# A decoder block of two attentions and a mixture of experts: layer norm folded into the projections, one queue for loads, stores and transposes

## What was changed

In self-attention and before the router, x is no longer normalized ahead of the product. The mean is taken out of the weights' columns instead (each row of a projection's weights has its own mean subtracted), and the scale 1/std of each token is applied to the product: `shift` applies it with the bias to q and k, the eviction of v applies it to v, the split of q applies it in the cross-attention (whose k and v come from the context), and the router's logits have it in their addition. The bias of v goes through the output weights once and joins the output bias, which GpSimd adds to x (`add_bias`). The host hands over x also in turned form, which is loaded for each sequence; GpSimd makes its low part. The cross-attention's weights are turned by the host. SyncE issues the loads of x and context and the stores of the residual besides the transposing DMAs. The setup of weights and constants is spread over the first windows, and the loads and splits of the first expert's weights and rows are done in the first block. All written orders are new.

```diff
 PE_ORDER = order_of("""
-    c4.rows_b a1.project_v a2.weigh c4.turn_max_b c3.project_v c4.columns_b a2.turn_back a1.rows_a c4.weigh
-    a2.turn_o a1.turn_max_a c4.turn_back a2.project_out c4.turn_o a1.columns_a c3.rows_a a0.turn_x r5.turn
-    c4.project_out c3.turn_max_a r5.logits a1.rows_b c3.columns_a c2.turn_x r6.rank a0.project_qk
-    a1.turn_max_b c2.project_qk a1.columns_b
+    c3.turn_x r6.logits a1.project_v a2.turn_max_b r7.rank c4.rows_b a2.columns_b c3.project_qk c4.turn_max_b
+    a2.weigh c4.columns_b c3.project_v a2.turn_back c4.weigh a2.turn_o a1.rows_a c4.turn_back a0.project_qk
+    a1.turn_max_a c4.turn_o a2.project_out a1.columns_a c3.rows_a r5.turn c4.project_out c3.turn_max_a
+    a1.rows_b c3.columns_a
 """)
...
 SP_ORDER = order_of("""
-    c5.turn a2.turn
+    a0.load c5.keep c1.load a1.turn c3.turn
 """)
...
+def scattered_in(i):
+    g = GROUP_OF[i]
+    k = i - GROUP_END[g] - 1 + GROUPS[g]
+    return GROUP_END[g] + (k if GROUPS[g] == GROUPS[0] else k // 2)
...
+        def act_first(a, s_kept):
+            a.wait_ge(loaded[0], 16)
+            a.wait_ge(s_kept[0], 16 * 8)
+            a.activation(flat[0], w1_raw.rearrange("p j n -> p (j n)"), ACT.Copy).then_inc(split[0], 1)
...
             def turn_x():
-                after(e, v["xn"], b)
+                after(e, ev["a"]["x_out"], b)
...
-                    m = e.transpose(wk[0][:, j * P:(j + 1) * P], t["xn"][:, j * P:(j + 1) * P], ident[:])
+                    m = e.transpose(wk[0][:, j * P:(j + 1) * P], xb(b)[:, j * P:(j + 1) * P], ident[:])
...
-            def linear(dst, src, i0, n, bias):
+            def linear(dst, src, i0, n):
...
-                if bias:
-                    m = e.matmul(dst, ones_r[:], bias2[:, i0:i0 + n, :].rearrange("p a d -> p (a d)"),
-                                 start=False, stop=True)
...
-                if s == "a":
-                    m = e.matmul(dst, ones_r[:], bias2[:, 3, :], start=False, stop=True)
...
             def turn():
-                after(e, rv["xn"], b)
+                after(e, ev["c"]["x_out"], b)
...
             def split_x():
-                after(e, v["xT_ps"], b)
+                if s == "a":
+                    e.wait_ge(s_xT[b % 2], 16 * (b // 2 + 1))
+                else:
+                    after(e, v["xT_ps"], b)
...
-            def norm_apply():
-                reuse(e, v["xT_ps"], b)
-                ln_dve_apply(e, t, v, b, t["xn"][:])
+            def shift():
+                after(e, v["qk_ps"], b)
+                after(e, v["rstd"], b)
+                reuse(e, v["qk_lo"], b)
+                e.scalar_tensor_tensor(shifted[:].rearrange("p n d -> p (n d)"), wk[1], rstd(t, b),
+                                       qk_bias[:].rearrange("p n d -> p (n d)"), ALU.mult, ALU.add).then_inc(v["shifted"], 1)
...
+            def split_x():
+                after(e, v["xT_hi"], b)
+                e.tensor_tensor(t["xT_lo"][:, 0].rearrange("p j q -> p (j q)"), x_now[:, b % 2],
+                                t["xT_hi"][:, 0].bitcast(F32).rearrange("p j q -> p (j q)"),
+                                ALU.subtract).then_inc(v["xT_lo"], 1)
+
+            def add_bias():
...
+                e.tensor_tensor(xb(b), xb(b), out_bias[:], ALU.add).then_inc(v["biased"], 1)
...
+            def load():
...
+                buf, made, loads, src = (ctx_now, v["ctx_lo"], s_ctx, ctx) if s == "c" else (x_now, v["xT_lo"], s_xT, x_turned)
+                reuse(e, made, b - 1)
+                if b > 1:
+                    e.wait_ge(loads[b % 2], 16 * (b // 2))
+                e.dma_start(buf[:, b % 2], src[b]).then_inc(loads[b % 2], 16)
+
+            def keep():
+                after(e, v["x_out"], b)
+                e.dma_start(out[b * SEQ:(b + 1) * SEQ, :], xb(b)).then_inc(s_kept[b // 8], 16)
...
-            turns(sp, SP_ORDER, sp_layer, None)
-            sp.wait_ge(s_wT, 8)
-            load_first(sp)
-            sp.wait_ge(s_kept, 16 * BATCH)
+            turns(sp, SP_ORDER, sp_layer, None, ahead={("c", "keep", 24 + 2 * i): [lambda i=i: load_weights(sp, i)] for i in range(3)})
+            for g, m in enumerate(GROUPS):
+                sp.wait_ge(s_scat[g], m * TOPK * 16)
+            load_rows(sp)
...
+arrays = {... "x_turned": turned_context(given x) ...}          # on the host, as ctx before
+    for n in ("Wq", "Wk", "Wv", "Wo"):
+        arrays[f"in_L0_xattn_{n}"] = turned_weight(arrays[f"in_L0_xattn_{n}"])
```

More of the change, by code:

```diff
@@ L109 @@
 """)
 DVE_ORDER = order_of("""
[L111 to L115, removed]
+    a2.split_qk c5.turned_max_b c4.rotate a0.norm_stats r7.which_float a0.norm_aggr r8.rank_of a3.invert
@@ L116 @@
+    a3.normalize r8.limit c4.split_qk r8.place r6.norm_apply a2.max_a c5.invert c5.normalize a2.turned_max_a
+    a1.shift r7.one_hot a3.residual r7.chosen c3.norm_stats c4.max_a c3.norm_aggr r7.total c4.turned_max_a
+    c5.residual a2.max_b r5.norm_stats r6.logits r5.norm_aggr a2.turned_max_b c3.split_x r7.ranks r6.top
+    r6.which c4.max_b
 """)
 POOL_ORDER = order_of("""
-    r6.gap a0.norm r5.norm c2.split_ctx c2.norm r7.scatter r6.gates c2.rotate
+    a2.add_bias a1.split_x c3.norm a0.norm c3.split_ctx r8.scatter r7.gates r5.norm c3.rotate r6.gap
@@ L159, in build @@
[L159 to L165, removed]
+        s_scat = [whole.enter_context(nc.semaphore(f"rows{g}_scattered")) for g in range(len(GROUPS))]
@@ new lines, in build, with load_weights @@
+        s_rows = [whole.enter_context(nc.semaphore(f"rows{h}_loaded")) for h in range(2)]
+        split = [whole.enter_context(nc.semaphore(n)) for n in ("w1_high_ready", "w1_low_ready", "w2_high_ready", "w2_low_ready")]
+        s_b1t = whole.enter_context(nc.semaphore("b1_ready"))
+        def load_weights(sp, i):
+            s_w1, s_w2, s_b1, s_b2 = loaded
+            if i == 0:
+                sp.dma_start(w1_raw, W1[0].rearrange("(j c) n -> c j n", c=P)).then_inc(s_w1, 16)
+                sp.dma_start(b1_rows[:], b1.rearrange("e (m p) -> (e m) p", p=P)).then_inc(s_b1, 16)
+            elif i == 1:
+                sp.dma_start(w2_raw, W2[0].rearrange("(m c) n -> c m n", c=P)).then_inc(s_w2, 16)
+            else:
+                sp.dma_start(b2_t[:], b2.rearrange("(a e) d -> a e d", a=1).broadcast_to([P, EXPERTS, DIM])).then_inc(s_b2, 16)
@@ new lines, in load_rows, with act_second @@
+        def load_rows(sp):
+            for h in range(2):
+                start = h * (CAP // 2)
+                sp.dma_start(expert_rows[h][:], xg[start:start + CAP // 2, :].rearrange("(t p) d -> p t d", p=P)).then_inc(s_rows[h], 16)
+        def act_first(a, s_kept):
+            a.wait_ge(loaded[0], 16)
+            a.wait_ge(s_kept[0], 16 * 8)
+            a.activation(flat[0], w1_raw.rearrange("p j n -> p (j n)"), ACT.Copy).then_inc(split[0], 1)
+        def act_second(a, s_kept, s_b1T, b1_turned):
+            a.wait_ge(loaded[1], 16)
+            a.wait_ge(s_kept[2], 16 * 8)
+            a.activation(flat[2], w2_raw.rearrange("p m n -> p (m n)"), ACT.Copy).then_inc(split[2], 1)
+            a.wait_ge(s_b1T, 1)
+            a.activation(b1_t[:], b1_turned, ACT.Copy).then_inc(s_b1t, 1)
@@ new lines, in dve_first, with pe_first @@
+        def dve_first(d, s_kept):
+            d.wait_ge(split[0], 1)
+            d.wait_ge(s_kept[1], 16 * 8)
+            d.tensor_tensor(flat[1], w1_raw.rearrange("p j n -> p (j n)"), flat[0].bitcast(F32), ALU.subtract).then_inc(split[1], 1)
+        def pe_first(pe, bank, s_b1T):
+            pe.wait_ge(loaded[2], 16)
+            n = EXPERTS * HIDDEN // P
+            pe.transpose(bank[:, 0:n], b1_rows[:], ident[0:n, 0:n]).then_inc(s_b1T, 1)
+        attention(nc, x, x_turned, ctx, (wq, wk, wv, wp), (bq, bk, bv, bp), (Wq, Wk, Wv, Wo), Wr, br, rope_cos, rope_sin,
+                  xg, out, x_all, ident, w_raw, s_scat, expert_rows, load_weights, load_rows, act_first, act_second, dve_first, pe_first)
@@ L167, in attention @@
+        experts(nc, W1, W2, w1_raw, w2_raw, (w1_hi, w1_lo, w2_hi, w2_lo), b1_t, b2_t, expert_rows, loaded, s_rows, split, s_b1t,
+                xg, out, ident)
+def attention(nc, x, x_turned, ctx, w_self, b_self, w_cross, Wr, br, rope_cos, rope_sin, xg, out, x_all, ident,
+              w_raw_all, s_scat, expert_rows, load_weights, load_rows, act_first, act_second, dve_first, pe_first):
     with ExitStack() as es:
@@ L246, in attention @@
         s_zero, s_zeros = sem("rows_zeroed"), sem("zeros_ready")
-        s_kept = sem("residual_stored")
+        s_kept = [sem(f"residual{i}_stored") for i in range(4)]
+        s_b1T = sem("b1_turned")
         s_turned = {s: [sem(f"{s}_qk_turned{i}") for i in range(2)] for s in "ac"}
@@ L423, in project_out @@
                 for j in range(KT):
-                    m = e.matmul(dst, t["oT"][:, j, :], w_out[s][:, j, :], start=j == 0, stop=s == "c" and j == KT - 1)
-                if s == "a":
-                    m = e.matmul(dst, ones_r[:], bias2[:, 3, :], start=False, stop=True)
```

(108 more changed lines are left out.)

365 lines of the change are left out of this document (190 added, 175 removed).

## The computation

```python
def woq_linear(x, w, b):                       # weights rounded to 8 bits, by row
    return x @ fake_quant_w(w).T + b
# self-attention, 16 heads of 16
q, k, v = (heads(woq_linear(x, w, b)) for w, b in ((wq, bq), (wk, bk), (wv, bv)))
out = softmax(q @ k.T * D ** -0.5) @ v
return woq_linear(out, wp, bp)
...
# cross-attention: q from x; k and v from ctx; no biases
q, k = apply_rope(query @ Wq.T), apply_rope(key @ Wk.T)
return (softmax(q @ k.T / sqrt(D)) @ v) @ Wo.T
...
# experts: 8, two for each token, at most 1024 tokens each, in order of tokens
topv, topi = top_k(xf @ Wr + br, 2); gates = softmax(topv)
h = gelu(xg @ W1 + b1); out = h @ W2 + b2      # added back to each token, times its gate
...
x = x + attn(_layernorm(x))
x = x + xattn(_layernorm(x), ctx_1024, ctx_1024)
x = x + ffn(_layernorm(x))
```

## Baseline

| what | value |
|---|---|
| time, median of 3 runs (lowest to highest) | 1080.35 us (1074.98 to 1081.56) |
| the profiled execution's own time | 1077.96 us |
| its span in the profile | 1075.0 us |
| mean granted TensorE clock | 0.941 of full |

### Its profile

The page is one execution under the profiler, slowest core; times in us unless marked ns, Lnnn a source line. Parts: engine busy times, 40 slices in busy tenths (PEclk is TensorE's granted clock), DMA queues, the critical chain, the costliest instruction groups (busy, mean ns, idle before and its releaser), DMA issues. The chain is left out here.

```text
span 1075.0 us, 25548 instructions
## 1 busy us (share of the span) xinstructions
PE 930.8 (87%) x9797; PEld 776.6 (72%) x9797; DVE 707.0 (66%) x1878; ACT 484.2 (45%) x835; POOL 430.5 (40%) x598
## 2 busy tenths in 40 slices
PE   2379899998999899999998642999999999999996
PEld 2256777777777677777776421888888889898886
DVE  7247788887888778888887521656555555546553
ACT  2134555555555555656555211443434433334342
POOL 4011213233335334434433552427354454545372
PEclk8589999999999999999999755999999999999999
DMA  9723525444354444535444511316060605244232
GB/s 312 284 56 60 89 56 95 76 80 99 91 105 94 87 95 95 103 78 104 89 84 73 172 46 48 111 28 157 1 157 5 152 10 147 39 117 104 53 36 24
DMA packets 182067, 99.72 MB, mean 93 GB/s; under 512 B 137587, under 2 KB 176824, under 8 KB 180817
## 3 DMA queue, kind: packets, MB, share of 16 engines
q1 hardware_dynamic: 160464, 75.30, 29.7%
q0 software_dynamic: 12288, 14.69, 7.8%
q10 hardware_dynamic: 9216, 8.39, 2.4%
HBM read 37.41 MB, written 29.62 MB: 62 GB/s over the span
## 5 line engine op out<-in xcount | busy, mean ns | idle before, releaser
L1027 PE MATMUL o_bank<-w_hi,g_hi 128*128 128x256 f32 x512 | 150.6, 294 | 11.3 <-DVE g_lo L1135 11.3
L1055 ACT ACTIVATE act_out<-h_bank,b_now 128x512 f32<-128x512 f32 x128 | 87.3, 689 | 151.9 <-PE h_bank L1010 135.2
L1027 PE MATMUL o_bank<-w_hi,g_lo 128*128 128x256 f32 x512 | 146.3, 286 | 0.0
L1027 PE MATMUL o_bank<-w_lo,g_hi 128*128 128x256 f32 x512 | 146.2, 286 | 0.0
L1096 POOL TENSOR_TENSOR w_lo<-w_raw,w_hi 128x2048 fp32r<-128x2048 f32 x15 | 69.1, 4607 | 142.5 <-ACT w_hi L1068 79.5
L1133 DVE CAST g_hi<-act_out 128x512 fp32r<-128x512 f32 x128 | 87.2, 681 | 49.7 <-ACT act_out L1055 49.5
L1107 POOL DMA_INDIRECT out<-yw,token x64 | 104.7, 1636 | 16.3 <-issue 16.1
L1027 PEld LDWEIGHTS o_bank<-w_hi,g_hi 128*128 128x128 f32 x512 | 98.6, 193 | 16.3 <-DVE g_lo L1135 16.2
L1158 DVE TENSOR_TENSOR y<-o_bank,b_t 128x256 f32<-128x256 f32 x64 | 27.2, 425 | 118.2 <-PE o_bank L1027 118.0
L1010 PE MATMUL h_bank<-xT_hi,w_hi 128*128 128x512 f32 x256 | 101.9, 398 | 2.6 <-issue 2.6
L718 POOL TENSOR_TENSOR rot<-rope 128x512 f32<-128x512 f32 x32 | 40.7, 1272 | 152.7 <-DVE rope L587 152.7
(11 more groups left out here) (206 smaller groups left out, 2350.5 us busy)
## 6 DMA issues: line engine op xcount, KB each, us to landing
w_raw<-in_L_ffn_W SPq DMA_DIRECT2D x16, 1024.0 KB, 8.1
expert_rows<-r_xn SPq DMA_DIRECT2D x8, 1040.0 KB, 17.5
rows<-expert_rows SPq DMA_DIRECT2D x16, 520.0 KB, 4.3
ctx_now<-in_ctx ACTq DMA_DIRECT2D x32, 128.0 KB, 2.7
out<-x_all ACTq DMA_DIRECT2D x32, 128.0 KB, 1.7
x_all<-in_x SPq DMA_DIRECT2D x1, 3968.0 KB, 16.1
expert_rows<-r_xn,r_sidx POOLq DMA_INDIRECT x64, 2.5
b_t<-in_L_ffn_b SPq DMA_DIRECT2D x1, 1024.0 KB, 10.7
```

The costliest lines, as they stand in the source:

```text
L1027: mm = pe.matmul(o_bank[r % 2][:, 0:DIM], l[:, m, r * P:(r + 1) * P], w[:, m, :], start=k == 0, stop=k == 3 * MT - 1)
L1055: a.activation(act_out[m % 2][:], h_bank[m % 4][:], ACT.Gelu, bias=b1_now[:, m:m + 1]).then_inc(gelu_s, 1)
```

## Expected

The prediction took TensorE to set the pace of the windows. From 1080 us it took 25 for the windows, 14 for the hand-over and 4 for the start, giving 1037 us, with a range of 1020 to 1060.

## On the chip

Change in run time: +0.32%.

| what | before | after |
|---|---|---|
| time, median of 19 runs each (lowest to highest) | 1079.19 us (1074.26 to 1083.12) | 1082.57 us (1078.84 to 1088.01) |
| ratio, 95% interval | | 1.0032 (1.0017 to 1.0046) |
| span of the profiled execution | 1075.0 us | 1077.5 us |

A forecast was written before the change was run, and what follows sets the result against it.

The forecast's parts named there:

- The start: Before the first windows: earlier weights save perhaps 4 us, though the load of x and the zeroing still hold the DMA queues.
- what leaves TensorE's queue should leave the time: First block's windows: TensorE sets the pace, so its removed work shortens them; 32 us over 32 windows, counted as 25 us.
- two thirds: Self-attention windows: share of the removed TensorE spans counted as saved, 12 of 18.7 us in twelve windows, 1.0 us each.
- The hand-over: Last residual to first expert matmul: denser scatters, a router turning the residual itself and earlier expert fetches save about 14 us.
- the expert stage: Behind the hand-over: claimed untouched by the change, with no term in the sum.
- The rival: Windows: SyncE's ordered waits delay transposes, 1.0 us longer each, 1094 us; slower by over 1% had a chance of 0.04.

## Looking back

### Why the prediction was wrong

The forecast was 1037 us, and the changed kernel took 1082.57 us against 1079.19 us before. The main cause is that the windows of the first block, in which each engine runs its written order once for a sequence, did not get shorter although TensorE had less to do in them: 22 of them took 374.42 us before and 376.21 us after. They were to give 25 of the forecast 43 us. A start that came later instead of sooner then ate up what the other stretches gained.

**The start turned a small gain into a small loss.** The prediction gave the start 4 us of gain, from weights that are ready earlier. The first self-attention residual (the addition of that attention's output to x) came 15.9 us later instead (81.16 against 65.26 us). VectorE works through one written order; the norm statistics of the second sequence stand in it ahead of the setup of the weights, and they waited 22.61 us for the 4 MB load of the rest of x, until 28.62 us, so the weights, which the kernel before began at 4.69 us, began at 29.18 us. With the setup put ahead of those statistics and nothing else changed, they began at 9.94 us, the residual came at 71.30 us and the kernel took 1075.26 us, a ratio of 0.9959 (0.9937 to 0.9981) to the kernel before: the changed kernel's 0.3% loss becomes a 0.4% gain. The remaining 6 us at the first residual are not undone by it: the first transposing DMA, begun at 32.18 us, spent 16.57 us at its issue behind the traffic of x and zeros. They don't last, though. The ninth self-attention residual came at 202.40 us before, at 211.93 us in the changed kernel and at 202.67 us with the setup put ahead, so this one wait accounts for nearly all of the start's lasting loss. The prediction named the traffic; it did not look at what stands ahead of the weights in VectorE's new order.

**The step that failed, and the largest term, was "what leaves TensorE's queue should leave the time".** It was read from TensorE's busy time (187.94 of 200 us at full clock) and gave 25 us. In 22 windows between the same two self-attention residuals TensorE's work fell from 350.60 to 340.99 us, and the windows went from 374.42 to 376.21 us: nothing was gained. Two sizes were off as well. The work that left was 0.44 us a window and not 1.0 us: the five matmuls' spans add up to 1.56 us a window, of which 28% were work that left, where the prediction counted two thirds. And VectorE hardly got lighter (308.05 and 306.56 us), since one pass of 512 elements took the place of what left it. But the mechanism itself was wrong: six more matmuls of the cross-attention's projection in every window, 0.64 and 0.70 us of TensorE, lengthened a window by 0.28 us in the kernel before and 0.24 us in the changed one. An engine that was busy 94% of a stretch did not set its pace alone.

The Trainium skill, Perfetto Trace Analysis, section Identifying the Most-Contended Engine, says that busy time of matmuls is a poor measure of how near a kernel is to its limit, because they are pipelined, and that the busy share of weight loads, beside the share of peak arithmetic, is the better one. The trace agrees that there was more room than the 94% told: the weight loads were busy for 280.21 of those 374.42 us, 75%. By that share VectorE, busy for 308.05 us or 82%, stands ahead of TensorE, and the section advises to optimize the engine with the highest share first. The runs bear that out no better here: one more pass of VectorE (0.41 us) in each window lengthened it by 0.17 us in the kernel before and 0.11 us in the changed one.

**What sets the windows.** Not the work of one engine alone: with the pass of VectorE added, 13 us in all, the changed kernel took 4 to 5 us longer, and for the kernel before the times (1081.44 against 1079.48 us) tell no difference. The latency of work that passes from engine to engine counts. With the transposing DMAs halved, so that they landed in 3.1 to 3.3 us instead of 4.4 to 4.6, both kernels became 21 to 22 us faster (ratios to before 0.9828 and 0.9799), and a window 16.57 us in both. And with one item of VectorE's order put earlier, to issue a transpose sooner, the changed kernel became 9 to 10 us slower (1092.4 us). A lighter TensorE is worth something if the orders around it stay: the kernel before without its bias matmuls took 1069.29 us (0.9894, 0.9845 to 0.9944). The changed kernel, which leaves these and two transposes out, has new orders and new stages, and its windows are no shorter; what TensorE saved reappears as waits for the turned queries and keys, 26.2 us in 22 windows against 8.7 us. Those waits alone don't explain it, since with the transposes halved they fall to 4.6 us and the two kernels still have equal windows, the changed one now waiting 12.1 us for a copy of ScalarE's.

The two traces suggest why the saving had nothing to shorten. I followed the 22 windows back from their last residual, from each instruction to what the profile gives as its release, or to the one before it on its engine. In the kernel before, this chain lies on TensorE for 45% of its time, and 0.7 us of each window in it are matmuls that the change removes. In the changed kernel it lies on TensorE for 20%, on VectorE for 31% (18% before) and on the transposing DMAs for 27% (17% before), three quarters of that for the cross-attention's. One pass through the chain in the changed kernel:

```profile
322.89 1.28 POOL L796 TENSOR_TENSOR rot<-rope 128x512 f32<-128x512 f32 x1 [0.78 <-DVE rope L642]
...
326.77 1.32 SPq L848 DMA_TRANSPOSE c_qkT<-c_qk  x1
...
331.31 0.40 PE L423 MATMUL c_banks<-c_qkT 64*128 64x128 f16 x8 [0.58 <-DMA c_qkT<-c_qk]
...
331.75 1.22 DVE L657 TENSOR_REDUCE c_nm<-c_banks 128x8 bf16<-128x1024 f32 x1 [0.55 <-PE c_banks L423]
```

GpSimd rotates the cross-attention's queries and keys, ScalarE and VectorE split them, the DMA turns them, TensorE makes the scores and VectorE takes their maxima; TensorE's part in these 10 us is 0.4 us. The chain also fits the failed move in VectorE's order, which helped the self-attention's transpose (1.2 us of the chain in each window, the cross-attention's 3.4) and put the maxima later. But this is a reading of inferred releases and not an experiment. Which of the new orders or stages made this chain the long one stays open: no run took the fold with the old orders, and the runs with halved transposes take away traffic too and leave the scores out.

**The hand-over was right in mechanism and too large in size.** The prediction took 14 us off between the last residual and the first expert matmul. The last scatter is issued sooner (19.3 us after the last residual instead of 22.5, 3.2 us), and the first rows and weights are ready at the block's end (3.7 us): 31.83 us instead of 38.75, 6.9 us in all. The stretch ahead of it, from the last self-attention residual to the last cross-attention residual, grew by 2.2 us, for a reason that was not looked for.

**One stretch was called untouched and wasn't.** The prediction had the expert stage unchanged; from its first matmul to the end it took 402.85 instead of 407.22 us, 404.68 us in the changed kernel with the weights first. The split of the first expert's second weights had moved out of it, in part. The first expert's second group of tokens began 26.2 us after the stage's first matmul instead of 27.6, so the move can explain 1.4 us at most there. Behind the first 23 us the mean granted clock was 0.99 against 0.98, and 0.98 again with the weights first, which fits the rest; no run separates the two.

**The rival was close in sign but not in cause.** The prediction's other case, 1094 us, had SyncE hold transposes behind its loads and stores, with 1 us more in each window. A window took 0.08 us more. SyncE was waiting for VectorE at all 24 transposes of twelve windows, so its additional items held none up.

The stretches of the profiles add up to the whole: 15.9 us to the first self-attention residual, -4.3 us to the last one (of which -6.4 us in the first eight windows), 2.2 us to the last cross-attention residual, -6.9 us at the hand-over and -4.4 us in the expert stage make 2.5 us, the difference of the spans.

### What to carry to other kernels

An engine that is busy 94% of the time need not set the pace. Before a saving is counted in full, measure what some more work of that engine costs, and look for the chain of latencies (here projection, split, transposing DMA, scores) that the freed time runs into. The waits that one engine shows for a transfer don't tell what a shorter transfer is worth: TensorE waited 8.7 us for the transposes in 22 windows of one kernel and 26.2 us in the other, and halved transposes made both 21 to 22 us faster. When setup is spread over the first turns of an in-order queue, go through what now stands ahead of it; one item that waited 22.61 us for a large load held the weights until 29.18 us, which could have begun at 9.94 us. A change that brings new orders along with less work has to be priced window by window, since one moved item cost more here than 0.7 us of matmuls in each window.

### What the runs showed of the hardware

The transposing DMA took less time with less data: 128 rows of 2048 values of two bytes landed in 4.4 to 4.6 us (median), 128 rows of 1024 in 3.1 to 3.3 us. Its issue took from 1.32 to 3.35 us in the cross-attention of the changed kernel; with half the size the median was 1.23 to 1.24 us and the longest 2.5 us. In the start, while the DMA engines moved 424 GB/s of loads and zeros, one issue took 16.57 us.
